# A graph network kernel: window positions packed into words and read a chunk ahead by TensorE, and four holds per chunk for GpSimd's gathers

## The edit

The positions of a chunk are packed by VectorE, in the preparation, into three integer words: two with four positions of five bits and an edge position of three bits, the third with four positions of four bits and an edge position. TensorE reads three words in the first layer (two in the second) and unpacks a position by a shift and a mask. In the first layer two sets of registers alternate, and the read for the next chunk stands ahead of the edge sums of this one; in the second layer the read of a chunk stands behind the picks of the next chunk. GpSimd holds before its third, fifth and seventh gather of a chunk, in place of before its fifth alone.

```diff
+WORDS, AT_BITS, EDGE_AT, HALF_BITS, HALF_EDGE_AT = 4, 5, 20, 4, 16
...
+            fours = at_f.rearrange("p (c h i) -> p c h i", h=2, i=HALF)
+            upper, halves = edges[:, :, :], half_edge[:, :]
+            for i in reversed(range(HALF)):
+                k.link(v.scalar_tensor_tensor(out=words_f[:, :, 0:2], in0=upper, scalar=float(1 << AT_BITS), in1=fours[:, :, :, i], op0=ALU.mult, op1=ALU.add))
+                k.link(v.scalar_tensor_tensor(out=words_f[:, :, 2], in0=halves, scalar=float(1 << HALF_BITS), in1=half_at[:, :, i], op0=ALU.mult, op1=ALU.add))
+                upper, halves = words_f[:, :, 0:2], words_f[:, :, 2]
+            v.tensor_copy(t.pe_row[:, :, 0:3], words_f[:, :, :])
...
-            def half_way(c):
-
-                if layer == 0:
-                    hold(pool, co.product_done, c)
+            def keep_pace(c, i):
+
+                if i == 6:
+                    hold(pool, z_done, c - 6)
+                elif layer == 0:
+                    hold(pool, *((a_done, 2 * c - 12) if i == 2 else (co.product_done, c)))
                 else:
-                    hold(pool, picked, 2 * c - 10 if not (isinstance(c, int) and 2 * c - 10 > 2 * PICKED) else 2 * PICKED)
+                    hold(pool, picked, 2 * c - 12 + i // 2 if not (isinstance(c, int) and c - 6 >= PICKED) else 2 * PICKED)
...
-                    if i == HALF:
-                        half_way(c)
+                    if i in (2, 4, 6):
+                        keep_pace(c, i)
...
+            n_words = 2 if layer else 3
+            regs = [[pe.alloc_register(f"{name}_words{k}_{i}") for i in range(n_words)] for k in range(2)]
...
+            def load_words(into, c):
+                pe.load(into, t.pe_row[0:1, bass.ds(c, 1), 0:n_words].rearrange("p a b -> p (a b)"))
+
+            def positions(words):
+
+                w = [pe.snap(r, min_val=0, max_val=(1 << 23) - 1) for r in words]
+                field = lambda k, shift, bits, top: ((w[k] >> shift) & ((1 << bits) - 1)).with_bounds(min_val=0, max_val=top)
+                at = [field(i // HALF, AT_BITS * (i % HALF), AT_BITS, HALF_MAX_AT if layer == 0 and i < HALF else MAX_AT) for i in range(CHUNK)]
+                at += [field(h, EDGE_AT, 3, TW - 1) for h in range(2)]
+                if layer == 0:
+                    at += [field(2, HALF_BITS * i, HALF_BITS, HALF_MAX_AT) for i in range(HALF)] + [field(2, HALF_EDGE_AT, 3, TW - 1)]
+                return at
+
+            if layer == 0:
+                load_words(regs[0], 0)
...
-                    pe.load(regs, t.pe_row[0:1, bass.ds(c, 1), :].rearrange("p a b -> p (a b)"))
-                    if layer == 0:
-                        pe.load(half_regs, t.half_row[0:1, bass.ds(c, 1), :].rearrange("p a b -> p (a b)"))
-                    limits = [MAX_AT] * CHUNK + [TW - 1] * 2 + [HALF_MAX_AT] * HALF + [TW - 1]
-                    if layer == 0:
-                        limits[0:HALF] = [HALF_MAX_AT] * HALF
-                    at = [pe.snap(r, min_val=0, max_val=limit) for r, limit in zip(regs + half_regs, limits)]
+                    at = positions(regs[j % 2]) if layer == 0 else None
...
+                    if layer == 0 and not (isinstance(c, int) and c == CHUNKS - 1):
+                        load_words(regs[1 - j % 2], c + 1)
                     if layer == 1 and not (isinstance(c, int) and c + 1 >= PICKED):
                         pick_rows(c + 1, 1 - j % 2)
+                    if layer == 1:
+                        load_words(regs[0], c)
+                        at = positions(regs[0])
```

More of the change, by code:

```diff
@@ L151, in prepare @@
         at_f, edge_f, copy_f = sb("at_f", [1, TILES], F32), sb("edge_f", [1, CHUNKS], F32), sb("copy_f", [1, CHUNKS + 2, 2], F32)
+        edges, words_f = sb("edges", [1, CHUNKS, 2], F32), sb("words_f", [1, CHUNKS, 3], F32)
         half_at, half_edge = sb("half_at", [1, CHUNKS, HALF], F32), sb("half_edge", [1, CHUNKS], F32)
@@ L256, in _ @@
             g.memset(wrong[:, :], 0.0).then_inc(consts_set, 1)
-            g.memset(t.pe_row[:, :, :], 0).then_inc(consts_set, 1)
+            g.memset(edges[:, :, :], 0.0).then_inc(consts_set, 1)
             pool.wait_ge(consts_set, 8)
@@ L370, in _ @@
             k.link(v.tensor_tensor(by_chunk(at_f[:, :]), by_chunk(n0[0:1, :]), spread(start[0:1, 0:CHUNKS], 1), ALU.subtract))
-            v.tensor_copy(t.pe_row[:, :, 0:CHUNK], by_chunk(at_f[:, :]))
             second_lo = half_lo[0:1, 0:HALVES].rearrange("p (c h) -> p c h", h=2)[:, :, 1]
@@ L374, in _ @@
                                    second_lo.unsqueeze(2).to_broadcast([1, CHUNKS, HALF]), ALU.subtract))
-            v.tensor_copy(t.half_row[:, :, 0:HALF], half_at[:, :, :])
             k.link(v.tensor_tensor(half_edge[:, :], second_lo, by_chunk(n0[0:1, :])[:, :, HALF - 1], ALU.subtract))
             k.link(v.tensor_scalar(half_edge[:, :], half_edge[:, :], float(TW - 1), None, ALU.min))
-            v.tensor_copy(t.half_row[:, :, HALF], half_edge[:, :])
             last_n0 = by_chunk(n0[0:1, :])[:, 0:CHUNKS - 1, CHUNK - 1]
@@ L381, in _ @@
             k.link(v.tensor_scalar(edge_f[:, 0:CHUNKS - 1], edge_f[:, 0:CHUNKS - 1], float(TW - 1), None, ALU.min))
-            v.tensor_copy(t.pe_row[:, 0:CHUNKS - 1, CHUNK], edge_f[:, 0:CHUNKS - 1])
-            v.tensor_copy(t.pe_row[:, 1:CHUNKS, CHUNK + 1], edge_f[:, 0:CHUNKS - 1])
+            k.link(v.tensor_copy(edges[:, 0:CHUNKS - 1, 0], edge_f[:, 0:CHUNKS - 1]))
+            k.link(v.tensor_copy(edges[:, 1:CHUNKS, 1], edge_f[:, 0:CHUNKS - 1]))
+            fours = at_f.rearrange("p (c h i) -> p c h i", h=2, i=HALF)
[5 more added lines that the diff above has]
+            v.tensor_copy(t.pe_row[:, :, 0:3], words_f[:, :, :])
             wide = [1, CHUNKS + 2, 2]
@@ L1085, in _ @@
             m_ = nc.tensor
-            regs = [pe.alloc_register(f"{name}_at{i}") for i in range(PE_ROW)]
-            half_regs = [pe.alloc_register(f"{name}_half_at{i}") for i in range(HALF_ROW if layer == 0 else 0)]
-            ends = [[pe.alloc_register(f"{name}_end{k}_at{i}") for i in range(PE_ROW)] for k in range(2 if layer else 0)]
+            n_words = 2 if layer else 3
+            regs = [[pe.alloc_register(f"{name}_words{k}_{i}") for i in range(n_words)] for k in range(2)]
+            ends = [[pe.alloc_register(f"{name}_end{k}_{i}") for i in range(n_words)] for k in range(2 if layer else 0)]
+            def load_words(into, c):
[10 more added lines that the diff above has]
+                load_words(regs[0], 0)
             if layer == 0:
@@ L1208, in group @@
                         for k, r in enumerate(ends):
-                            pe.load(r, t.pe_row[0:1, bass.ds(CHUNKS - 2 + k, 1), :].rearrange("p a b -> p (a b)"))
-                    pe.load(regs, t.pe_row[0:1, bass.ds(c, 1), :].rearrange("p a b -> p (a b)"))
-                    if layer == 0:
-                        pe.load(half_regs, t.half_row[0:1, bass.ds(c, 1), :].rearrange("p a b -> p (a b)"))
-                    limits = [MAX_AT] * CHUNK + [TW - 1] * 2 + [HALF_MAX_AT] * HALF + [TW - 1]
-                    if layer == 0:
-                        limits[0:HALF] = [HALF_MAX_AT] * HALF
-                    at = [pe.snap(r, min_val=0, max_val=limit) for r, limit in zip(regs + half_regs, limits)]
+                            load_words(r, CHUNKS - 2 + k)
+                    at = positions(regs[j % 2]) if layer == 0 else None
                     if layer == 0 and j == 1 and not is_first and not is_last:
@@ L1269, in _ @@
                 q, parity = GROUPS - 1, (GROUPS - 1) % 2
-                places = [[pe.snap(r, min_val=0, max_val=MAX_AT if i < CHUNK else TW - 1) for i, r in enumerate(end)] for end in ends]
+                places = [positions(end) for end in ends]
                 def last_edges(j):
@@ L1953, in program @@
         t.type_id = sb("type_id", [P, 2], F32)
-        t.pe_row, t.copy_at = sb("pe_row", [1, CHUNKS, PE_ROW], I32), sb("copy_at", [1, CHUNKS + 2, 2], I32)
+        t.pe_row, t.copy_at = sb("pe_row", [1, CHUNKS, WORDS], I32), sb("copy_at", [1, CHUNKS + 2, 2], I32)
         t.slow = sb("slow", [1, 1], I32)
@@ L1964, in program @@
         t.key = first_only.enter_context(nc.sbuf_tensor("key_table", [P, TILES], BF16, side="right"))
-        t.half_row = first_only.enter_context(nc.sbuf_tensor("half_row", [1, CHUNKS, HALF_ROW], I32, side="right"))
         t.half_copy_at = first_only.enter_context(nc.sbuf_tensor("half_copy_at", [1, CHUNKS + 2, 4], I32, side="right"))
```

## What the kernel has to compute

```python
def _rel_layer(h, src, dst, etype, norm, V, comp, loop_w, bias, activation):
    c = comp[etype]
    m = jnp.zeros((src.shape[0], out_dim), h.dtype)
    for b in range(num_bases):
        xb = h @ V[b]
        m = m + c[:, b, None] * xb[src]
    m = m * norm
    agg = jax.ops.segment_sum(m, dst, num_segments=h.shape[0])
    out = agg + bias + h @ loop_w
    return jax.nn.relu(out) if activation else out

def _gcn_conv(x, W, b, src, dst, norm, num_nodes):
    h = x @ W
    msg = h[src] * norm[:, None]
    out = jax.ops.segment_sum(msg, dst, num_segments=num_nodes)
    return out + b
```

## Baseline

| | |
|---|---|
| median of 3 runs | 2593.97 us (2588.68 to 2602.89) |
| profiled execution, own time | 2596.77 us |
| its span in the profile | 2594.7 us |
| mean granted TensorE clock | 0.803 of full speed |
| TensorE busy | 1874.3 us (72%) |
| VectorE busy | 1534.3 us (59%) |
| GpSimd busy | 1401.7 us (54%) |
| ScalarE busy | 356.7 us (14%) |

### Profiler output for the unedited kernel

One profiled execution on the slowest core, in us unless ns is written; L12 is line 12 of the kernel. 1 busy time (PEld: TensorE's weight loads), 2 busy tenths in 40 slices (PEclk: granted clock), 3 DMA queues, 4 the chain that ended last, 5 costly groups with the idle time before them and its releaser, 6 DMA issues. The chain is left out here.

```text
span 2594.7 us, 40804 instructions
## 1 busy us (share of the span) xinstructions
PE 1874.3 (72%) x12305; PEld 1360.7 (52%) x12306; DVE 1534.3 (59%) x2196; ACT 356.7 (14%) x869; POOL 1401.7 (54%) x1527
## 2 busy tenths in 40 slices
PE   1367766767777666677744787877888878876898
PEld 1355555555555555555523565555555555544565
DVE  5767777777777777777562454545545545541243
ACT  2012112122112112112200000000000000000110
POOL 6566565566566556554066666566566566654000
PEclk7568788787777788778766788888898888886999
DMA  4222222222222322322111211112222222222264
GB/s 128 56 68 74 70 70 71 69 69 64 75 68 63 78 66 64 78 67 52 42 49 49 49 50 49 48 48 67 78 69 80 51 81 61 69 67 65 78 234 142
DMA packets 194039, 186.57 MB, mean 72 GB/s; under 512 B 109132, under 2 KB 166973, under 8 KB 193946
## 3 DMA queue, kind: packets, MB, share of 16 engines
q0 software_dynamic: 45760, 93.81, 14.2%
q1 hardware_dynamic: 140134, 87.49, 11.9%
q10 hardware_dynamic: 8052, 4.04, 0.5%
HBM read 159.75 MB, written 25.47 MB: 71 GB/s over the span
## 5 line engine op out<-in xcount | busy, mean ns | idle before, releaser
L803 POOL DMA_INDIRECT ring<-h_rows,rel_idx x1312 | 1255.1, 957 | 799.4 <-issue 363.0
L974 DVE TENSOR_TENSOR rel_pick<-rel_src_row,dve_bank 128x1664 bf16<-128x1664 int32 (+1 forms) x268 | 486.3, 1815 | 449.9 <-PE rel_ps_p L1189 174.1
L1246 PE MATMUL rel_ps_z<-rel_C,ring 128*128 128x56 f32 x3100 | 440.0, 287 | 108.6 <-issue 98.5
L1246 PEld LDWEIGHTS rel_ps_z<-rel_C,ring 128*128 128x128 f32 x3100 | 438.6, 210 | 133.1 <-issue 117.5
L1189 PE MATMUL rel_ps_p<-rel_h_parts,rel_pick 128*128 128x384 bf16 x1150 | 300.2, 393 | 33.3 <-issue 33.2
L1176 PE MATMUL rel_ps_p<-rel_h_parts,rel_pick 128*128 128x384 bf16 x1100 | 247.2, 388 | 98.3 <-issue 52.8
L1344 ACT ACTIVATE rel_ZT<-rel_ps_z 128x304 f32 x292 | 114.2, 426 | 1318.4 <-PE rel_ps_z L1246 727.4
L1334 ACT ACTIVATE rel_A<-rel_ps_a 128x500 f32 x292 | 165.5, 603 | 666.1 <-PE rel_ps_a L1133 414.4
L1176 PE MATMUL carried<-rel_h_parts,rel_pick 128*128 128x384 bf16 x1100 | 213.7, 346 | 57.8 <-issue 49.8
L1176 PEld LDWEIGHTS rel_ps_p<-rel_h_parts,rel_pick 128*128 128x128 bf16 x1100 | 120.8, 113 | 212.4 <-issue 149.0
L1176 PEld LDWEIGHTS carried<-rel_h_parts,rel_pick 128*128 128x128 bf16 x1100 | 109.2, 102 | 150.2 <-issue 85.2
(11 more groups left out here) (227 smaller groups left out, 1824.2 us busy)
## 6 DMA issues: line engine op xcount, KB each, us to landing
ring<-h_rows,rel_idx POOLq DMA_INDIRECT x1312
A_slabs<-rel_A SPq DMA_DIRECT2D x25, 800.0 KB
A_slot<-A_slabs SPq DMA_DIRECT2D x25, 800.0 KB, 4.5
early_slot<-A_slabs SPq DMA_DIRECT2D x18, 896.0 KB
rel_types<-edge_types SPq DMA_DIRECT2D x97, 100.0 KB
rel_src_row<-in_src_dram SPq DMA_DIRECT2D x134, 64.0 KB
last_slot<-A_slabs SPq DMA_DIRECT2D x4, 512.0 KB, 5.7
ring<-h_rows,idx_table POOLq DMA_INDIRECT x118
```

The costliest lines, as they stand in the source:

```text
L803: g_.indirect_dma_start(ring[:, s * CHUNK + i, :], None, rows_in, bass.IndirectOffsetOnAxis(ap=idx[which][:, n:n + 1], axis=0)).then_inc(l ...
L974: v.tensor_tensor(pick[:, b0:b0 + n, :], src_row[s][:, :].unsqueeze(1).to_broadcast(shape), node_ids[:, b0:b0 + n].unsqueeze(2).to_broadca ...
L1246: ins = m_.matmul(bank(ps_z[s], NB)[:, :, bass.ds(at[i], TW)], ring[:, first + i, :], C[s][:, i, :, :], start=False, stop=(i == n - 1))
```

## Timing with the edit

Change in run time: +1.6%.

| | before | after |
|---|---|---|
| median of 10 runs | 2597.62 us (2588.68 to 2602.89) | 2637.15 us (2626.57 to 2650.36) |
| ratio to before | 1 | 1.0158, 95% interval 1.0132 to 1.0183 |
| profiled execution, own time | 2596.77 us | 2639.93 us |
| its span | 2594.7 us | 2637.9 us |

The account below looks back on a forecast made before the run. The prediction took TensorE to set the pace in the first layer; 98 chunks x 0.9 us gave 2594 - 88 = 2506 us, the second layer and holds nothing. It was placed at 2520 us, range 2445 to 2605 us.

Parts of the forecast that it names:

- Where the gaps come from: First layer, chunk start: TensorE's "issue" gaps, 2.9 us per 12.2 us chunk, stand where the two register reads sit.
- what the removed gap is worth: First layer: 2.9 us gap less 0.9, 0.7 and about 0.4 us leaves 0.9 us per chunk, 88 us in all.
- The cost of the unpacking: First layer: 38 register operations per chunk at 0.035 us, 1.3 us, a third hidden behind busy matmuls, so 0.9 us.
- The forecast's way to a slower end: Both layers: operations cost 0.1 us, none hidden, near 2750 us; half hidden, near 2600 us; slower given 0.16.
- That a read behind queued matmuls is covered by them: First layer: three-word read behind picks and coefficient product is partly covered by queued matmuls, 0.7 us per chunk left exposed.
- GpSimd's holds: Extra holds wait on TensorE's progress seven chunks back; gathers are issued well ahead, so no effect was given.
- The second layer: Issue gaps of 1.1 us per chunk: 0.3 us less before, as much again after; net nothing, 30 us either way.

## Review

### Why the prediction was wrong

The forecast was 2520 us, faster; measured were 2637.15 us, slower by 1.6%. The main cause of the slower time is the unpacking. With neither shifts and masks nor reads of the words the kernel took 0.983 of the time before, in place of 1.0158, a difference of about 85 us, and in the changed kernel's trace TensorE is idle during a read of the words for only 3.4 us of 1700 us. Against these 85 us stands a gain of only 44 us, and this gain is what the forecast had wrong.

- **Where the gaps come from** was right. The idle time of 2.9 us at a chunk's start came with the read of 15 values; from 300 to 1200 us these reads took 222.0 us for 73 chunks, 0.20 us a value. With three words the gaps disappeared. The Trainium skill (page "Runtime: NRT & Kernel Launch", section "Instruction fetch mechanics") gives about 200 ns for each register of such a load, and the trace agrees in the mean.
- **The step that failed: what the removed gap is worth.** Of 2.9 us per chunk the forecast left 0.7 us for the new read and 0.4 us for waits on VectorE, and took the other 1.8 us as won, 176 us over the first layer. With every read and all unpacking gone, the whole kernel won 1.7%, 44 us. The shortfall of 132 us is the whole distance from the forecast's sum of 2506 us to the measured time. The idle time turned into other waits: in the run without reads and unpacking TensorE waited, from 300 to 1200 us, 69.8 us for the row that VectorE reduces (3.2 us before), 21.8 us for ScalarE (none before), and 71.5 us before the edge sums, where the profile names no releaser (19.8 us before). VectorE's part is shown by a run: in the second chunk of each group VectorE needs over 14 us from the released pick to the reduced row, in the kernel before too, and with its sum of degrees cut short the changed kernel took 1.0019 of the time before in place of 1.0158, 36 us less. Another part went into the clock: from 300 to 1200 us the granted clock, whose two levels are 1.2 and 2.4 GHz, was 0.79 on average before, 0.76 with reads and unpacking gone and 0.73 in the changed kernel. How the rest divides stays open.
- **The cost of the unpacking** came out near the forecast, by luck. It was put at 0.9 us per chunk of the first layer, 88 us: 38 operations of 0.035 us, a third hidden. Measured are about 85 us for both layers, with other factors. The price was three times too low: four slab matmuls took 1.22 us in place of 0.61 us with six operations more between their starts, 0.10 us each, while 0.035 us is the pace of matmuls that need no register operation. The count was too high, since each of 15 positions is unpacked once and not at each of its 19 uses: 27 operations and not 38. And far more than a third is hidden: 27 operations of 0.10 us over 98 chunks are 265 us of the sequencer's time in the first layer alone. The forecast's way to a slower end named the right price, with 2750 us if nothing hides and 2600 us if half does. The second figure does not follow from its terms: half of 5.6 us is 2.8 us, against 4.0 us of reads, which is a gain and ends near 2480 us.
- **That a read behind queued matmuls is covered by them** holds for three words: the reads took 55.6 us from 300 to 1200 us and left TensorE idle for 3.1 us, 0.05 us per chunk, where 0.7 us was forecast. It does not hold for a long read: with 15 values read at the same place and no words, the reads took 194.4 us, TensorE was idle for 118.3 us of it, and the kernel took 1.0301 of the time before.
- **GpSimd's holds** were given nothing. For the change that held: with two holds in place of four the changed kernel took 1.0147, within the interval of 1.0158, and without unpacking and reads 0.9829 and 0.983. In the kernel before they cost 1.26% alone, so they are not harmless everywhere; how they do it is open.
- **The second layer** was given nothing, with 30 us either way; it became 21 us shorter in the profile, inside that range. The loss of 66 us is all in the first layer.

The gain and the cost were measured in one order only, first all reads gone, then words and unpacking added. What the short read would be worth with the positions at hand and nothing to unpack was not measured by itself.

### What to carry to other kernels

Idle time put down to "issue" at a place where registers are read is a cost of the sequencer, but it is not yet a gain. Ask of each gap what the other engines do in it: here 2.9 us per chunk stood at the reads, and with all reads gone the kernel won 44 us in all, because TensorE then waited for VectorE, for ScalarE and at its edge sums. A small gain of this kind is easily lost to the arithmetic that replaces the read, so count the register operations in the executed instructions, and price them between the matmuls that they stand between. A read ahead of its use is hidden when the matmuls queued before it last as long as it does: 0.8 us of picks covered three words, and did not cover 15 values of 2.9 us. And when an experiment leaves out the use of a value, look in the trace whether the read of it is still there.

### What was not expected of the hardware

- A shift or mask on TensorE's sequencer took 0.10 us between matmuls, three times the distance of two short matmuls (0.035 us). Where TensorE had just waited and the sequencer could run ahead, it cost nothing: four slab matmuls with their shifts and masks took 0.54 us in place of 1.22 us.
- A read of ten values into registers took from 1.08 to 4.09 us, so its time is not set by the number of values alone.
- A stop of TensorE was followed by slow matmuls: with the 15 values read behind the picks, after a stop of 3.14 us, eight edge matmuls took 1.93 us and four picks 1.49 us, against 0.99 and 0.81 us without one, at a granted clock of 0.50. In the stretch from 300 to 1200 us more time counted as busy (668 of 900 us at 0.73, against 636 at 0.79) for fewer matmuls, so a busier engine was no faster one.
- With four holds of GpSimd put into the kernel before, VectorE began a reduction 1.87 us after the picks that it waited for, in place of 0.04 us, with VectorE idle. The changed kernel has such a late start too, of 2.1 us. The cause is open.
- Stops of about 1.2 to 2.5 us inside the slab return at nearly the same places of the loop in the changed kernel (at 411.3, 518.3, 621.4 and 728.4 us, one round of the loop apart). The Trainium skill (page "Runtime: NRT & Kernel Launch", section "Instruction fetch mechanics") says that instructions are fetched in blocks of 256 and that a branch back out of the fetched window stalls. The loop's body holds about 200 register operations more than before; whether these stops are such fetches no run here shows.
